# Out stage of a four-layer graph network: rows normalised once in full precision, summed by full-precision products

**Profiler page.** How to read it: one execution, slowest core, us unless ns; L and a number is a source line. 1 busy time by engine, 2 the same in 40 slices (tenths; PEclk the granted TensorE clock), 3 DMA queues, 4 the chain that set the end, 5 groups by cost and what they waited for, 6 DMA issues and landing times.

```text
span 6308.3 us, 116418 instructions
## 1 busy us (share of the span) xinstructions
PE 5107.1 (81%) x30219; PEld 4016.9 (64%) x30219; DVE 4063.8 (64%) x15469; ACT 2755.9 (44%) x7059; POOL 3765.1 (60%) x3601
## 2 busy tenths in 40 slices
PE   0288888888887888888899999999997787756666
PEld 0165556555555667777677777777777776645555
DVE  8244444444444899999655555555557778778887
ACT  0143333333333899999411111111112333378887
POOL 1577777777777555555433333333327777777776
PEclk9988888888888999999999999999998989989999
DMA  9533333333333566656533343334337778756666
GB/s 204 188 66 66 66 64 65 66 66 63 66 66 58 168 192 193 192 190 192 160 117 118 118 118 118 118 118 118 117 92 226 246 244 251 248 168 186 187 185 177
DMA packets 600173, 893.41 MB, mean 142 GB/s; under 512 B 180827, under 2 KB 259865, under 8 KB 599321
## 3 DMA queue, kind: packets, MB, share of 16 engines
q1 hardware_dynamic: 440870, 609.09, 31.4%
q0 software_dynamic: 158336, 232.35, 17.7%
q10 hardware_dynamic: 915, 51.38, 2.4%
HBM read 607.11 MB, written 336.52 MB: 150 GB/s over the span
## 4 chain that ended last, share of the span: by engine, by line
PE 29%; POOL 24%; issue 19%; DVE 17%; DMA 8%; ACT 1%; DVEq 1%; POOLq 0%; SPq 0%; ACTq 0%
PE bank L1571 11%; PE bank L1576 11%; POOL rows L690 9%; POOL x L658 8%; POOL rows L646 7%; PE bank_pair L1661 3%; DMA x<-mout,sidx 3%; DMA rows<-z,wgidx 2%; DVE nstats L841 2%; DVE stats L841 2%; DVE nt L1130 2%; DMA rows<-x,wgidx 2%; DVE eq L1099 2%; DVE junk L867 2%; DVE eq L737 1%
## 5 line engine op out<-in xcount | busy, mean ns | idle before, releaser
L690 POOL DMA_INDIRECT rows<-x,wgidx x1176 | 1135.8, 966 | 632.9 <-ACT xn L1262 301.3
L690 POOL DMA_INDIRECT rows<-h,wgidx x588 | 554.9, 944 | 1077.0 <-DVE wgidx L1086 915.5
L646 POOL DMA_INDIRECT rows<-in_x_dram,gidx x784 | 775.0, 988 | 285.8 <-issue 222.5
L1341 ACT ACTIVATE nhid<-bank,gb 128x512 f32<-128x512 f32 x392 | 269.3, 687 | 1380.7 <-PE bank L1576 1380.7
L841 DVE BATCH_NORM_STATS2 stats<-rows 128x6 f32<-128x128 f32 x1960 | 425.7, 279 | 624.0 <-DMA rows<-in_x_dram,gidx 532.2
L1099 DVE TENSOR_SCALAR eq<-node_no,win_key 128x352 fp32r<-128x352 f32 (+2 forms) x2352 | 766.5, 381 | 19.7 <-PE bank_pair L1642 16.6
L1256 ACT ACTIVATE sd<-mv,eps_c 128x3 f32<-128x3 f32 (+1 forms) x490 | 145.6, 297 | 1412.2 <-DVE mv L845 1405.2
L1642 PE MATMUL bank_pair<-rows,eq 128*128 128x128 f32 x4704 | 597.3, 288 | 197.5 <-DMA rows<-z,wgidx 127.7
L690 POOL DMA_INDIRECT rows<-z,wgidx x588 | 603.5, 1026 | 239.1 <-issue 168.2
L1571 PE MATMUL bank<-gw,nhid 128*128 128x128 f32 x6272 | 735.9, 276 | 1.8 <-issue 1.8
L658 POOL DMA_INDIRECT x<-mout,sidx x392 | 636.7, 1624 | 137.3 <-issue 117.6
(11 more groups left out here) (161 smaller groups left out, 9839.3 us busy)
## 6 DMA issues: line engine op xcount, KB each, us to landing
na<-x SPq DMA_DIRECT2D x392, 256.0 KB, 2.9
x<-nt SPq DMA_DIRECT2D x196, 256.0 KB
h<-no SPq DMA_DIRECT2D x196, 256.0 KB
na<-h SPq DMA_DIRECT2D x196, 256.0 KB, 3.3
nb<-dinv_rows SPq DMA_DIRECT2D x196, 256.0 KB, 3.7
z<-no SPq DMA_DIRECT2D x196, 256.0 KB
na<-z SPq DMA_DIRECT2D x196, 256.0 KB, 2.7
nb<-x SPq DMA_DIRECT2D x196, 256.0 KB, 3.5
```

The costliest lines, as they stand in the source:

```text
L646: pool.indirect_dma_start(rows[:, new.slot(), s, :], None, of, bass.IndirectOffsetOnAxis(ap=gidx[:, new.slot(), s:s + 1], axis=0))\
L690: pool.indirect_dma_start(rows4(t)[:, s, :], None, of, bass.IndirectOffsetOnAxis(ap=wgidx[:, t.slot(4), s:s + 1], axis=0))\
```

**Timings so far.**

- time, median of 3 runs: 6307.23 us (6305.6 to 6313.36)
- profiled execution: time, span: 6310.29 us, 6308.3 us
- 5800 to 6000 us (out stage): PE, DVE, ACT, POOL busy: 132.97, 168.51, 164.64, 150.33 us
- the same stretch: gathers issued (POOL), granted TensorE clock, DMA share: 155, 0.95, 0.64
- 5460 to 5500 us (the stage before, x3): gathers issued, ACT busy: 31, 12.78 us

**Reference program.**

```python
h = jnp.maximum(_layernorm(x, axis=-1), 0.0)
x = x + _L3_gnn_ref(h, src, dst, L3_gnn_W, L3_gnn_b)

def _L3_gnn_ref(feature, src, dst, W, b):
    msgs = feature[src]
    agg = jax.ops.segment_sum(msgs, dst, num_segments=feature.shape[0])
    h = jnp.dot(agg, W) + b
    return jax.nn.relu(h)
```

**Modification.** ScalarE writes each tile of normalised rows once, to `xn` in full fp32, by the helper `normalise`; `high` is not written in this stage. VectorE's subtraction that made `low` is gone, with its semaphore. TensorE sums the rows of `xn` by the helper `sumsT`, three fp32 products a turn in place of six in fp32r; it waits for `eq` and for `xn`.

```diff
 (VectorE, w_out_step)
                 if two:
                     one_hot(w_out, two)
-                    dve.wait_ge(gra.xn_ready, two.n + 1)
-                    V.tensor_tensor(low[:, two.slot(), 0:TILES, :].bitcast(F32R), xn2(two)[:, 0:TILES, :],
-                                    high[:, two.slot(), 0:TILES, :], ALU.subtract).then_inc(out_split, 1)
 (ScalarE, w_out_step)
                     wait_past(act, gra.summed, at(1).n - 1)
-                    for s in range(TILES):
-                        if s == 0:
-                            act.wait_ge(gra.norm_ready, at(1).n + 1)
-                        for to in (high[:, at(1).slot(), s, :].bitcast(F32R), xn2(at(1))[:, s, :]):
-                            ins = S.activation(to, rows4(at(1))[:, s, :], ACT.Relu, bias=nmr[:, at(1).slot(), s:s + 1],
-                                               scale=rstd[:, at(1).slot(), s:s + 1])
-                    ins.then_inc(gra.xn_ready, 1)
+                    normalise(gra, at(1), TILES, ACT.Relu, xn2(at(1)), rows4(at(1)))
 (TensorE, w_out_step)
-                    pe.wait_ge(out_split, t.n + 1)
-                    wait_past(pe, w_out.sums_out, t.n - 1)
-                    for s, part_of in by_reach():
-                        for part in (low, high):
-                            ins = T.matmul(part_of(bank[t.slot()][:, :]), part[:, t.slot(), s, :].bitcast(F32R), part_of(eq[:, t.slot(), s, :]).bitcast(F32R),
-                                           start=(s == 1 and part is low), stop=(s == 2 and part is high))
-                    ins.then_inc(gra.summed, 1)
+                    pe.wait_ge(gra.eq_ready, t.n + 1)
+                    pe.wait_ge(gra.xn_ready, t.n + 1)
+                    sumsT(w_out, t, xn2(t)).then_inc(gra.summed, 1)
```

More of the change, by code:

```diff
@@ L353, in build @@
         split_ready = sem("gcn_rows_split")
-        out_split = sem("out_rows_split")
         own_added = sem("x3_own_rows_added")
```

**After the run.** The kernel needs nearly the same time, 0.26% less.

The kernel after took 6288.6 us (median of 8 runs, 6286.78 to 6295.16), the kernel before 6306.41 us beside it (8 runs, 6300.69 to 6313.36). The ratio is 0.9974, 95% interval 0.9963 to 0.9985: faster by 0.26%, some 17 us.

What follows compares the result with a forecast made beforehand. GpSimd's issue of gathers, 3.86 us a turn, was taken to bound the out stage; 2 us of waits, plus about 3 us saved and 1.5 us lost behind the last gather, gave some 3 us: 6304 us, range 6293 to 6313.

Steps and rivals of the forecast that it cites:

- GpSimd's issue of gathers bounds the stage.: Out stage: 588 gathers at 573.1 us plus 183.6 us of idle before them, 756.7 us or 3.86 us a turn.
- What ScalarE and VectorE save turns into idle time.: Out stage: removing ScalarE's 281.6 us of writes and VectorE's 107.7 us subtraction only leaves those engines idle; no other engine becomes the bound.
- Of the 20.1 us of waits for ScalarE's rows, 2 us are real.: Out stage: most of GpSimd's 20.1 us wait stands in for an issue gap it has anyway; 2 us was given as gain.
- TensorE's slower sums stay under the pace.: Out stage: full-precision sums add 0.76 us to TensorE's 2.57 us a turn, making 3.33, still under GpSimd's 3.86.
- The tail behind the last gather gets 1.5 us shorter: Behind the out stage's last gather: lighter writes and the missing subtraction save about 3 us, two slower sums give back 1.5 us.
- The strongest way to faster, 6287 us by the whole 20.1 us of waits.: Out stage: gathers wait for no engine, issue evenly, and all 20.1 us goes: 6287 us; faster by over 0.2% got 0.16.

**Why the prediction was wrong.**

The time fell by 0.26%, from 6306.41 to 6288.6 us, below the forecast range of 6293 to 6313 us; a fall of over 0.2% had been given a chance of 0.16. The main cause is VectorE's subtraction with both operands in SBUF, which went with the low half: it lengthened GpSimd's gathers, and their issue sets the pace. With the subtraction alone put into the changed kernel the time was 6307.17 us and a gather took 975 ns on average; with the same subtraction reading one operand from PSUM it was 6287.29 us and 952 ns; with the subtraction alone taken out of the kernel before it was 6288.63 us and 949 ns.

Part of this is a direct collision. In the kernel before, 43 of the 588 gathers ended 0.81 to 0.82 us after the subtraction's end, and took 5.9 us more than the usual 944 ns each. The larger part comes by way of the one-hot instructions (VectorE writes `eq`, the matrix that TensorE sums the rows with, in three of them just ahead of the subtraction). They hold gathers in the same way, 110 before and 21 after, 11.8 and 2.4 us. Why gathers meet them more often while the subtraction is there is open; with one operand of the subtraction in PSUM they held 38.

- *GpSimd's issue of gathers bounds the stage.* Right, and for that reason each nanosecond of a gather reaches the end: 24 ns less over 588 gathers is the 14.0 us that the busy time of the gathers fell by, most of the 16.1 us by which the out stage got shorter.
- *"What ScalarE and VectorE save turns into idle time."* This step failed, in VectorE's half. It took the 975 ns of a gather as a length that the other engines can't change, and counted VectorE's instruction only as 0.55 us of VectorE's time. The prediction looked for waits between the engines; this cost sits inside GpSimd's busy time, where no wait is shown. The gathers' 573.1 us, which the sum kept as they were, became 559.1 us. The sign was in the trace before: the median gather took 944 ns and the mean 975, and of the 131 over 1.0 us all but 3 overlapped the subtraction. For ScalarE the step held: with its second write alone put back into the changed kernel the time was 6291.53 us, ratio 0.997 to the kernel before (0.996 to 0.998).
- *Of the 20.1 us of waits for ScalarE's rows, 2 us are real.* A size somewhat off: GpSimd's idle time fell by 4.6 us, from 183.6 to 179.0. It is at the same floor with either the subtraction or the second write put back alone into the changed kernel (178.8 and 178.9 us), and the kernel before reached it by losing the subtraction alone; so ScalarE's second write did not make these waits by itself.
- *TensorE's slower sums stay under the pace.* Right: 404.0 us (410.8 us was taken), 3.16 us of work a turn (3.33 was forecast) against a pace of 3.75.
- *The tail behind the last gather gets 1.5 us shorter: 3 us saved by lighter writes and the missing subtraction, 1.5 us lost to slower sums.* Wrong in the profiled executions: it got 2.4 us longer, 25.4 us in place of 23.0. The slower sums are not shown to be the reason. The landing of the last gather alone took from 5.20 to 6.30 us in the six profiled executions. The kernel before without the subtraction, which still sums in the reduced format, had a tail of 25.3 us, and the changed kernel with the subtraction put back one of 23.7 us. In these two long tails TensorE's granted clock fell to 0.50 during the sums (from 6268 to 6271 us in the changed kernel); in the two short ones it stayed at 1.00.
- *The strongest way to faster, 6287 us by the whole 20.1 us of waits.* That the time came so near is luck: 4.6 us came from waits and 14.0 us from shorter gathers.

The Trainium skill says in its page "SBUF — State Buffer", section "Who interferes with whom", that a VectorE instruction with two SBUF inputs contends with a GpSimd instruction that reads SBUF, because its second input comes through a read interface that the two share. A gather reads its row numbers from `wgidx` in SBUF, and the runs here agree for the subtraction: 1056 ns with both operands in SBUF and 944 ns with one in PSUM, for a gather that starts 0.3 to 0.5 us after the subtraction. The same page, section "🔬 SBUF: two separate sides", has the one that comes second blocked fully, for the whole instruction of the other. The ends of the gathers agree with a block that lasts to the subtraction's end: they came 0.81 to 0.83 us after it, for a gather that started 0.30 us into the subtraction (1055 ns) and for one that started 0.05 us ahead of it (1418 ns, so 0.47 us lost). Which of the two started first does not settle it here: of six gathers that started 0.05 us ahead of the subtraction, three were held.

**What to carry to other kernels.**

Where GpSimd's issue of gathers sets the pace, compare the mean duration of a gather with its median, and look at the ends of the long ones: a collision lengthens busy time and shows in no wait, and a held gather ends a fixed time (here 0.81 to 0.83 us) after the VectorE instruction that held it. An overlap alone names the wrong instruction for many of them: of the 194 gathers that overlapped the subtraction only 43 ended that long after it. Price a VectorE instruction with two SBUF operands by the gathers it meets as well as by its own time; moving one operand to PSUM was worth as much here as removing the instruction. Measure a change to one stage from that stage's first instruction: ahead of it, executions of the same code differed by up to 20 us (first gather at 5522.35 to 5542.63 us).

**What the runs showed of the hardware that was not expected.**

A gather's duration depends on where the second operand of VectorE's subtraction lies: 975 ns on average over the stage with SBUF, 952 ns with PSUM, the instruction itself taking 549 and 541 ns.

The one-hot instruction reads one tensor from SBUF (`node_no`, compared with one number a partition), and gathers are long beside it as well: in the changed kernel, which has no subtraction, 21 gathers of 972 to 1147 ns ended 0.81 to 0.82 us after one of them. No run took it out or moved its operand.

TensorE's granted clock was 0.95 in 5800 to 6000 us before, with 132.97 us of work in it, and 1.00 after, with 168.39 us. The weight products, which the change does not touch, took 275 ns each after. The row of the same products among the groups of instructions of the kernel before, 5100 to 6300 us, has 289 ns:

```profile
L1606 PE MATMUL bank<-l3w,nT 128*128 128x128 f32 x1556 | 221.5, 289 | 0.0
```

With GpSimd setting the pace this has no visible part in the time. In the tail the clock did cost: after 2.5 us without work for TensorE it went from 1.00 to 0.50, and one turn's sums and weight products took 4.82 us where they took 3.16 us at 1.00 with the subtraction put back. A pause alone does not explain the fall: the kernel before had one of 2.75 us at the same place and stayed at 1.00.
